# A decoder layer in float32: an early ScalarE operation, constants ahead of the bias rows' wait, and a subtraction moved to GpSimd

### What does this kernel compute?

```python
def _L0_attn_ref(x, qkv_w, qkv_b, gate_w, gate_b, ln_g, ln_b):
    xn = _layer_norm(x, ln_g, ln_b)
    qkv = xn @ qkv_w + qkv_b
    q, k, v = jnp.split(qkv, 3, axis=-1)
    gate = jax.nn.sigmoid(xn @ gate_w + gate_b)
    k = k * gate
    q = jax.nn.elu(q) + 1.0
    k = jax.nn.elu(k) + 1.0
    attn = jnp.einsum('btd,bsd->bts', q, k)
    mask = jnp.tril(jnp.ones((T, T), dtype=attn.dtype))
    attn = attn * mask
    out_num = jnp.einsum('bts,bsd->btd', attn, v)
    out_den = jnp.sum(q * jnp.cumsum(k, axis=1), axis=-1, keepdims=True) + DEN_EPS
    return out_num / out_den

x = x + _L0_attn_ref(_layernorm(x), ...)          # self attention, causal, linear
x = x + _L0_xattn_ref(_layernorm(x), ctx, ...)    # 16 heads over 120 context rows
x = x + _L0_ffn_ref(_layernorm(x), ...)           # 8 experts, 2 per row, and a shared one
```

### Which lines change?

A ScalarE activation of two elements per partition now stands ahead of the wait for `cols`. ScalarE's wait for `cols2` moves from before turn 0 to just ahead of the gate's tanh, behind the context copy. GpSimd's wait for the bias rows moves from before `cols2` to just ahead of turn 0. The subtraction into `self_lo` goes from VectorE to GpSimd, between its k + 1 and its next power.

```diff
--- before.py
+++ after.py
@@ -483,6 +483,8 @@
                 k += n
             for dst, v in rows:
                 act.dma_start(dst[:], v.rearrange("(a d) -> a d", a=1).to_broadcast([P, D])).then_inc(rows_b_in, 16)
+            act.wait_ge(zeroed, 1)
+            act.activation(th[:, 0, 0:TT], minus_half[:], ACT.Identity)
             act.wait_ge(cols_s, 1)
 
             HI = ([(w13_hi[:, e], w13_sb[:, e]) for e in range(E)] +
@@ -614,6 +616,8 @@
                     act.copy(w13s_hi[:], w13s_sb[:]).then_inc(w13s_hi_s, 1)
                 if isinstance(i, int) and 1 <= i < 4:
                     high_parts(i - 1)
+                if isinstance(i, int) and i == 0:
+                    act.wait_ge(cols_ready, 4)
                 if has1:
                     gate_tanh(i)
                     k2_bias(i)
@@ -653,7 +657,6 @@
 
 
             norm_t(0)
-            act.wait_ge(cols_ready, 4)
             for i in range(4):
                 turn(i, True, i >= 1, i >= 2, True, i >= 3)
             with act.Fori(4, B - 1) as i:
@@ -840,6 +843,11 @@
                     rstd(i + 1, mv1, mv1_s, var1, var1_s, rstd1, rstd1_s, True, z1_s)
                 if has1:
                     k_plus(i)
+                if isinstance(i, int) and i == 0:
+                    pool.wait_ge(self1_s, 1)
+                    apart(pool)
+                    g.tensor_tensor(self_lo[:], low_room[:, 0:KC * 4 * D], self_lo[:],
+                                    ALU.subtract).then_inc(self_lo_s, 1)
                 if has3:
                     rstd(l, mv3, mv3_s, var3, var3_s, rstd3, rstd3_s, False, z3_s)
                 if has3:
@@ -859,7 +867,6 @@
 
 
             rstd(0, mv1, mv1_s, var1, var1_s, rstd1, rstd1_s, True, z1_s)
-            pool.wait_ge(rows_b_in, 16 * len(rows))
             pool.wait_ge(cols_s, 1)
             apart(pool)
             g.memset(cols2[:, 3, :], 0.5).then_inc(cols_ready, 1)
@@ -875,6 +882,7 @@
             pool.wait_ge(mpick_s, 2 * RG + 1)
             g.tensor_copy(mx_pick[:], pick_build[:]).then_inc(mpick_s, 1)
             pool.wait_ge(pair_s, 1)
+            pool.wait_ge(rows_b_in, 16 * len(rows))
             for i in range(4):
                 turn(i, True, i >= 1, i >= 2, True, i >= 3)
             turn(4, True, True, True, True)
@@ -1525,10 +1533,6 @@
                     q_elu(i)
                     k_elu(i)
                     v_bias(i)
-                if isinstance(i, int) and i == 0:
-                    dve.wait_ge(self1_s, 1)
-                    dve.tensor_tensor(self_lo[:], low_room[:, 0:KC * 4 * D], self_lo[:],
-                                      ALU.subtract).then_inc(self_lo_s, 1)
                 if more1:
                     norm1(i + 1)
                 if has3:
```

### What does the profiler show before the change?

The page is one execution under the profiler, slowest core; times in us unless marked ns, Lnnn a source line. Parts: engine busy times, 40 slices in busy tenths (PEclk is TensorE's granted clock), DMA queues, the critical chain, the costliest instruction groups (busy, mean ns, idle before and its releaser), DMA issues.

```text
span 833.5 us, 19670 instructions
## 1 busy us (share of the span) xinstructions
PE 708.5 (85%) x5826; PEld 572.2 (69%) x5827; DVE 552.1 (66%) x1444; ACT 340.5 (41%) x784; POOL 350.6 (42%) x494
## 2 busy tenths in 40 slices
PE   4588999999999999999999999885499999999900
PEld 3476777776777777767777777653388888888700
DVE  1455686785776877857758767655477777777646
ACT  2365564435435444354353443431044444444300
POOL 5233344444554454445544544423234444444410
PEclk9898999999999999999999999989699999999955
DMA  9600020012021021120210211334433333333179
GB/s 289 228 20 19 1 71 33 27 69 75 19 94 63 31 94 37 57 80 21 88 69 25 94 41 35 114 112 156 106 92 97 96 98 99 99 101 97 53 253 351
DMA packets 47980, 75.06 MB, mean 90 GB/s; under 512 B 5669, under 2 KB 32047, under 8 KB 47952
## 3 DMA queue, kind: packets, MB, share of 16 engines
q1 hardware_dynamic: 36000, 52.62, 19.6%
q0 software_dynamic: 6576, 16.95, 5.5%
q10 hardware_dynamic: 5376, 5.12, 1.9%
HBM read 46.19 MB, written 29.53 MB: 91 GB/s over the span
## 4 chain that ended last, share of the span: by engine, by line
PE 72%; DVE 12%; DMA 6%; issue 5%; ACT 2%; POOL 1%; DVEq 0%; ACTq 0%; SPq 0%; POOLq 0%
PE bank L1229 12%; PE bank L916 7%; PE bank L923 7%; PE quad L1229 6%; DVE o_t L1406 6%; PE quad L932 6%; PE bank L932 5%; PE quad L1071 4%; PE bank L1095 3%; DMA w_raw<-rows_out 3%; PE bank L996 3%; PE bank L940 2%; PE quad L1051 2%; PE bank L1237 2%; PE bank L950 2%
## 5 line engine op out<-in xcount | busy, mean ns | idle before, releaser
L897 POOL DMA_INDIRECT rows_out<-ek,dest_i x72 | 70.4, 978 | 111.2 <-DVE ek L1647 62.9
L575 ACT ACTIVATE p_full<-quad 120x1024 f32<-120x1024 f32 x64 | 62.0, 1021 | 78.2 <-PE quad L1075 78.2
L828 POOL DMA_INDIRECT rows_in<-xs,pos_cur x64 | 64.3, 1005 | 47.2 <-ACT xs L595 32.6
L1406 DVE RECIPROCAL o_t<-bank 128x512 f32<-128x512 f32 x16 | 53.7, 3358 | 28.0 <-PE bank L1095 28.0
L679 ACT ACTIVATE th<-bank 128x256 f32<-128x256 f32 x72 | 27.7, 384 | 108.3 <-PE bank L1229 108.3
L1391 DVE TENSOR_REDUCE mx<-quad 128x16 f32<-128x1920 f32 x32 | 68.9, 2152 | 3.0 <-PE quad L1051 3.0
L1637 DVE SCALAR_TENSOR_TENSOR gate<-th,bank 128x256 f32<-128x256 f32 x72 | 30.3, 421 | 51.1 <-ACT th L679 51.1
L1229 PE MATMUL bank<-w_hi,xe_hi 128*128 x144 | 58.8, 408 | 0.3 <-DVE xe_lo L1625 0.3
L1229 PE MATMUL bank<-w_lo,xe_hi 128*128 x144 | 57.4, 398 | 0.0
L1229 PE MATMUL bank<-w_hi,xe_lo 128*128 x144 | 57.3, 398 | 0.0
L932 PE MATMUL bank<-xn_hi,self_hi 128*128 128x256 f32 x180 | 56.2, 312 | 0.1
(11 more groups left out here) (210 smaller groups left out, 2151.9 us busy)
## 6 DMA issues: line engine op xcount, KB each, us to landing
xe<-rows_in SPq DMA_DIRECT2D x72, 128.5 KB
w_raw<-rows_out SPq DMA_DIRECT2D x16, 512.0 KB, 6.1
lo_part<-in_w SPq DMA_DIRECT2D x12, 512.0 KB, 3.9
lo_dram<-lo_part SPq DMA_DIRECT2D x12, 512.0 KB, 2.7
x_all<-in_x SPq DMA_DIRECT2D x16, 256.0 KB, 3.7
w_sb<-in_w SPq DMA_DIRECT2D x1, 4096.0 KB, 15.3
w_lo<-lo_dram SPq DMA_DIRECT2D x2, 2048.0 KB, 8.6
out<-x_all ACTq DMA_DIRECT2D x16, 256.0 KB, 6.2
```

The lines of the kernel that those rows point to most:

```text
L575: act.activation(p_t[:, h0:h0 + 2 * HR, :], quad[0:S, g:g + 2, :].rearrange("s g (e t) -> s (g e) t", e=HR), ACT.Exp).then_inc(exp_s, 1)
L828: g.indirect_dma_start(out=rows_in[:], out_offset=bass.IndirectOffsetOnAxis(ap=pos_cur[:, j, k:k + 1], axis=0), in_=xs[:, j, k, :], in_off ...
L897: g.indirect_dma_start(out=rows_out[:], out_offset=bass.IndirectOffsetOnAxis(ap=dest_i[:, s:s + 1], axis=0), in_=ey[:, s, :], in_offset=No ...
L1406: dve.reciprocal(o_t[:], half(DD)).then_inc(rec_s, 1)
```

### How long did it take before?

| what | value |
|---|---|
| median of 3 runs | 834.03 us (833.65 to 836.4) |
| time of the profiled execution | 835.27 us |
| its span in the trace | 833.5 us |
| TensorE matmul busy | 708.5 us (85%) |
| VectorE busy | 552.1 us (66%) |
| GpSimd busy | 350.6 us (42%) |
| ScalarE busy | 340.5 us (41%) |
| granted TensorE clock, mean | 0.954 |

### Did it help?

The kernel now needs 0.54% more time.

The changed kernel took 839.26 us (median of 6 runs, 838.26 to 840.18) beside 834.17 us of the kernel before: a ratio of 1.0054, with a 95% interval of 1.0037 to 1.0070. It is slower by about 4.5 us by that ratio, and by 5.1 us by the two medians. The profiled execution took 839.25 us, and its span is 837.5 us instead of 833.5.

What follows compares the result with a forecast made beforehand. The prediction took the first batch to be bound by one chain of dependent steps across engines, with TensorE waiting; 1.9 + 1.0 = 2.9 us off 834.0 gave 831.1 us, between 827.8 and 834.3.

Steps and rivals of the forecast that it cites:

- the early table load and constants: Before batch 0's gate projection: loading ScalarE's table early and ending the context copy's wait starts the projection near 12.6 instead of 14.50, saving 1.9 us.
- costs nothing, narrowly: Subtraction on GpSimd: 4.8 us from about 22.4 to 27.2, ScalarE's casts ending near 30.2, when batch 1's normalised rows arrive.
- the mask 1.0 us sooner after the scores: Batch 0, VectorE: without the 2.28 us subtraction on its path, the mask need not wait from 28.64 to 29.70, about 1.0 us.
- The named risk: TensorE's clock near 35 us: if the moved work makes one more stretch at 0.50, some 3 us return, ending at 834.2.

### Why was the prediction wrong?

**The outcome's main cause.** The change was forecast to save 2.9 us (831.1 us) and cost about 4.5 by the ratio of 1.0054 (839.26 beside 834.17 us). The cause is the subtraction on GpSimd. With it moved alone the kernel took 838.98 us (1.0055), and with it back on VectorE and the rest of the change kept 833.26 us (0.9988), both beside 834.35. While GpSimd subtracts for 4.50 us, VectorE's ELU of the queries, which reads two tensors from SBUF, takes 4.26 us instead of 0.69. TensorE, which waits for it, then idles 5.5 us and goes on at half its clock, and this costs about as much again as the hold. Cut into eight pieces of the same total size, the subtraction stretched it only to 1.16 us (834.45 us in all); a memset of 3.52 us at the same place left it at 0.69.

The Trainium skill, "SBUF — State Buffer", section "SBUF: two separate sides", states this rule: VectorE and GpSimd share one pair of ports, the instruction that starts first takes it "for the whole instruction" and the other blocks, and a VectorE instruction with two SBUF inputs contends only with a GpSimd one that reads SBUF. No trace shows the ports, but the durations agree: the ELU ended 0.5 us after the subtraction did, the pieces freed it early, and the memset left it alone.

**Step that held: the early table load and constants, 1.9 us.** The gate projection was to start near 12.6 us and started at 12.57 instead of 14.50. In the times this gain cannot be told from nothing: the two parts alone gave a ratio of 0.9988, with an interval of 0.9974 to 1.0002.

**Step that failed: the move "costs nothing, narrowly".** The prediction priced the subtraction on GpSimd well (4.8 us, measured 4.50), and asked only whether GpSimd and ScalarE would be done in time. It took an engine with no common data as free to run beside VectorE. That term was put at nothing, and it cost 3.6 us in the hold and some 2.7 more in the clock. VectorE's ELU of the queries was due in just that time, the other work of VectorE stood behind it, and the scores wait for them. The profile of before held the warning. In batch 0 its timeline has the same VectorE normalisation twice, first alone, then beside a GpSimd product that reads SBUF:

```profile
29.06 0.73 DVE L1310 TENSOR_SCALAR z<-x_all,mv,rstd 128x256 f32<-128x256 f32 x2
...
35.57 1.18 POOL L799 TENSOR_TENSOR k_pair<-k,pair_mask 128x240 f32<-128x240 f32 x2
35.64 1.26 DVE L1310 TENSOR_SCALAR z<-x_all,mv,rstd 128x256 f32<-128x256 f32 x2 [1.19 <-POOL rstd L769]
```

It takes 0.73 us alone and 1.26 beside GpSimd. It reads one tensor from SBUF and the ELU two, so the size of the ELU's hold could not be read from it, only that VectorE is not free beside GpSimd. The GpSimd subtraction that served as the price, 2.40 us for 1024 columns, was a misleading neighbour: beside it VectorE reduced a tile that lies in PSUM.

```profile
45.33 2.16 DVE L1391 TENSOR_REDUCE mx<-quad 128x16 f32<-128x1920 f32 x1 [0.77 <-PE quad L1051]
```

Its mean over all 32 is 2152 ns, so this one was not held.

**Step that was half right: the mask 1.0 us sooner after the scores.** The mask does follow the scores at once (0.04 us instead of 1.06), but the scores came late.

**The named risk came true, as a consequence.** The prediction's way to no gain was one more stretch at half clock, for about 3 us. TensorE was idle for 5.5 us behind the held ELU, the granted clock fell from 1.00 to 0.50 near 27 us, and the scores took 2.90 us instead of 1.55. With eleven unused matmuls in that gap the clock stayed at 1.00, and the kernel took 837.00 us (1.0022): the clock's part is 2.7 us. The hold makes about as much again above the kernel with the subtraction back, 2.8 us: near the 3.6 us of the hold less the 1.0 us won at the mask. The price of 3 us came close, but the forecast did not work it out from any rows, and the measured part is known only to within some 2 us, so part of that is luck. The risk was named without its cause, and was counted as the only loss where two came together.

**The sum in the trace**, up to batch 0's denominators: 2.5 us ahead when the query's ELU starts (1.9 at the gate projection, and most of the rest in the context products behind it, 1.33 us instead of 1.90), 3.6 lost in the hold, 1.35 in the scores at half clock, 1.0 won at the mask, and 1.4 lost in the value products: +2.8 us (34.70 instead of 31.91). It grows to 3.5 by the experts' first matmul and 4.0 at the end. Where the last half microsecond arises was not tried. Why the early start shows less in the times than in its trace is only in part known: the stretch at half clock is not of one length. It is some 20 us long in the trace of the changed kernel and some 17 in that of the kernel with the move alone, which was 1.8 us behind at the denominators (36.48 us) and only 0.45 at the head scores (47.80). And of six executions of the changed kernel, the four with a mean granted clock of 0.945 or 0.946 took 839.25 to 840.18 us, the two with 0.952 took 838.26 and 838.27.

### What carries over to other kernels?

Before work goes to GpSimd, list what VectorE does in the same microseconds, and from which memory it reads: two engines without common data may still exclude each other. If a long GpSimd instruction that reads SBUF has to run beside VectorE's SBUF work, cut it into pieces; here that brought back the time of the kernel before (834.45 us), and no gain. And on a chain on which TensorE waits, a delay of some microseconds should be priced twice, once as itself and once for the clock afterwards, as here 2.8 and 2.7 us.

### What did the runs show of the hardware?

- A held VectorE instruction shows no idle time. The hold is inside its duration (0.69 against 4.26 us), so it is found by comparing the least, median and most of one line, not among the waits.
- Filling a gap with work nobody needs paid: eleven matmuls (4.91 us) took about 2.3 us off the changed kernel (839.26 and 837.00 us, two sessions). The kernel without the move remained faster still.
- GpSimd pays for pieces: 6.51 us for eight of 256 columns against 4.50 us for one instruction of 2048, with VectorE's own instructions between them.
- The first eight matmuls at 12.57 us took 3.75 us, while sixteen of the same shape at 17.29 us took 3.63, though the granted clock reads 1.00 over both. They ran at the pace of the later stretch at 0.50 (3.78 us for eight), so here the recorded clock does not account for TensorE's pace in its first microseconds. With the subtraction back on VectorE, the same eight took 3.35 us from the same start.
